# A graph convolution and a Mamba block on one core: rows of B and C by broadcasting transfers, and a loop written out

### What does this kernel compute?

```python
x = x + (adj @ (layernorm(x) @ gnn_W) + gnn_bias)
h = layernorm(x) @ W_fc1.T + b_fc1                     # 512
u, z = split(h @ W_in.T)                               # 1024 each
u = silu(causal_conv4(u) + conv_b)
dt, B, C = split(u @ W_xproj.T, [32, 48])              # 32, 16, 16 per token
delta = softplus(dt @ W_dt.T + b_dt)
# for every token t, channel d, state n (16 states):
#   H = exp(delta * -exp(A_log)) * H + delta * u * B[t, n]
#   y[t, d] = sum over n of H * C[t, n]
x = x + ((y + u * D) * silu(z)) @ W_out.T @ W_fc2.T + b_fc2
```

### What was edited?

Four things are changed at once.

- The loop over the chunks is written out in the programs of all five engines; the semaphore targets become constants.
- The folded bias: DVE sums `W_in * b_fc1` over the four blocks of 128 rows, so that 16 one-column matmuls stay of 64.
- The rows of B and C are stored to DRAM (`rows`, 32 KB) by a transfer that ACT issues, and come back in eight transfers per chunk, each of two pairs of states to all 128 partitions (512 KB). The split, the spreading matmuls and the copies are gone. `tensor_work` counts the slots of these transfers (`BURST`) as filled by 1.5 more, which places less of the graph product there.
- The projections of z (the gate) come later, two of them after the x projection, and the SiLU of z is taken one chunk later than that of u.

```diff
-G_U, G_C, G_Z = (2, 3, 5, 7), (4, 6, 8, 10), (9, 11, 12, 13)
-G_XP = 14
+G_U, G_C, G_Z = (2, 3, 5, 7), (4, 6, 8, 9), (10, 11, 13, 14)
+G_XP = 12
+BURST = (57, 58, 59, 60, 61, 62, 63, 0)
...
-AT_Z = (28, 31, 33, 35)
+AT_Z = (32, 34, 49, 50)
-AT_SILU = 37
-AT_XP = 43
-AT_XD = 47
-AT_SPLIT = 48
+AT_SILU = 33
+AT_XP = 41
+AT_XD = 45
-AT_DT = (50, 51, 13, 16)
+AT_DT = (46, 47, 13, 16)
...
-BC_SEQ = sorted([(np_ + 56 + 3 * w, w, np_) for np_ in range(PAIRS) for w in range(2)])
+BC_SEQ = sorted([(np_ + 56 + 2 * w, w, np_) for np_ in range(0, PAIRS, 2) for w in range(2)])
...
-    w += 0.5 * sum(at % SLOTS == i for at in BC_AT)
+    w += 1.5 * (i in BURST)
...
                 if i == AT_XD:
                     act.wait_ge(p_mm, count(s, h, GROUPS, G_XP + 1))
-                    act.activation(xd[:, :], m_bank[in_bank(G_XP)][:, 0:T], ACT.Copy).then_inc(xd_read, 1)
+                    act.activation(xd[:, :], m_bank[in_bank(G_XP)][0:2 * R, 0:T], ACT.Copy).then_inc(xd_read, 1)
+                    act.wait_ge(xd_read, count(s, h, 1, 1))
+                    act.dma_start(rows[h], xd[0:R, :]).then_inc(rows_stored, 16)
...
-            def read_bc(s, h, n):
+            def spread_bc(s, h, n):
+                _, w, np_ = BC_SEQ[n]
+                if n == 0:
+                    act.wait_ge(rows_stored, count(s, h, 16, 16))
                 if not (isinstance(s, int) and s == 0 and h == 0):
-                    act.wait_ge([bx_done, pr_done][w], count(s, h, SLOTS, np_ + 1 - PAIRS))
-                act.wait_ge(p_mm, count(s, h, GROUPS, G_BC + n + 1))
-                act.activation(bc[:, w, np_, :], m_bank[in_bank(G_BC + n)][:, :], ACT.Copy).then_inc(bc_done, 1)
+                    act.wait_ge([bx_done, pr_done][w], count(s, h, SLOTS, np_ + 2 - PAIRS))
+                first = w * NS + 2 * np_
+                src = rows[h, first:first + 4, :].rearrange("n t -> (n t)").unsqueeze(0).to_broadcast([P, 4 * T])
+                act.dma_start(bc[:, w, np_:np_ + 2, :].rearrange("p n t -> p (n t)"),
+                              src).then_inc([b_landed, c_landed][w][np_ // 2], 16)
...
-            with act.Fori(1, n_sup - 1) as s:
+            for s in range(1, n_sup - 1):
                 iteration(s)
...
+            for k in range(DMT):
+                by = cols[:, C_B1 + k:C_B1 + k + 1]
+                if k == 0:
+                    dve.tensor_scalar(wsum, win[:, k, :], by, None, ALU.mult).then_inc(bias_sum, 1)
+                else:
+                    dve.wait_ge(bias_sum, k)
+                    dve.scalar_tensor_tensor(wsum, win[:, k, :], by, wsum, ALU.mult, ALU.add).then_inc(bias_sum, 1)
...
+                    pe.wait_ge(bias_sum, DMT)
                     for e in range(2 * E):
-                        for k in range(DMT):
-                            ins = pe.matmul(dst[:, e:e + 1], win[:, k, e * P:(e + 1) * P],
-                                            cols[:, C_B1 + k:C_B1 + k + 1], start=(k == 0), stop=(k == DMT - 1))
+                        ins = pe.matmul(dst[:, e:e + 1], wsum[:, e * P:(e + 1) * P], one[:, :], start=True, stop=True)
```

More of the change, by code:

```diff
@@ L8 @@
 F32 = mybir.dt.float32
-BF16 = mybir.dt.bfloat16
 ALU = mybir.AluOpType
@@ L51 @@
 G_MEAN, G_VAR = 0, 1
-G_U, G_C, G_Z = (2, 3, 5, 7), (4, 6, 8, 10), (9, 11, 12, 13)
-G_XP = 14
-G_BC = G_XP + 1
-GROUPS = G_BC + 2 * PAIRS
+G_U, G_C, G_Z = (2, 3, 5, 7), (4, 6, 8, 9), (10, 11, 13, 14)
+G_XP = 12
+GROUPS = G_Z[-1] + 1
+BURST = (57, 58, 59, 60, 61, 62, 63, 0)
 def in_bank(n):
-    return 0 if n in (G_MEAN, G_VAR) else (n + (n < G_BC)) % 2
+    return 0 if n in (G_MEAN, G_VAR) else (n + 1) % 2
 DT_BANK = (0, 1, 1, 0)
@@ L84 @@
 AT_C = (20, 24, 27, 30)
-AT_Z = (28, 31, 33, 35)
+AT_Z = (32, 34, 49, 50)
 AT_UREAD = (18, 21, 24, 27)
 AT_CREAD = (22, 26, 29, 32)
-AT_ZREAD = (30, 33, 35, 36)
-AT_SILU = 37
-AT_XP = 43
-AT_XD = 47
-AT_SPLIT = 48
-AT_DT = (50, 51, 13, 16)
[L96 to L99, removed]
-BC_SEQ = sorted([(np_ + 56 + 3 * w, w, np_) for np_ in range(PAIRS) for w in range(2)])
[L103 to L109, removed]
+AT_ZREAD = (36, 37, 51, 53)
+AT_SILU = 33
+AT_XP = 41
+AT_XD = 45
+AT_DT = (46, 47, 13, 16)
+AT_DTREAD = (47, 48, 14, 17)
+AT_SP = (48, 3, 15, 24)
+AT_FIX = (51, 6, 18, 35)
+AT_ADD = (53, 8, 20, 37)
+BC_SEQ = sorted([(np_ + 56 + 2 * w, w, np_) for np_ in range(0, PAIRS, 2) for w in range(2)])
 def count(s, h, per, n):
@@ L173, in graph_mamba_program @@
 def graph_mamba_program(nc, adj_g, x_tok, x_fm, gnn_w, w_fc1, w_in_t, w_out, w_fc2_t, w_xp_t, w_dt_t,
-                        columns, ident_in, pick_in, behind_in, support, out):
+                        columns, ident_in, support, rows, out):
     n_sup = adj_g.shape[0] // 2
@@ L208, in graph_mamba_program @@
         ysb = sb("ysb", [P, E, T])
-        xd = sb("xd", [P, T])
-        xr1, xr2 = xc[:, 0, :], xc[:, 1, :]
-        xs = sb("xs", [P, T], BF16)
+        xd = sb("xd", [2 * R, T])
         spa = sb("spa", [P, 2 * T])
@@ L223, in graph_mamba_program @@
         wo = sb("wo", [P, E, F])
-        wxp = sb("wxp", [P, E, P])
-        wdt = sb("wdt", [P, DI])
+        wxp = sb("wxp", [P, E, 2 * R])
+        wdt = sb("wdt", [2 * R, DI])
         cols = sb("cols", [P, C_ALL])
@@ L231, in graph_mamba_program @@
         ones = sb("ones", [P, P])
-        pick = sb("pick", [96, R], BF16)
-        behind = sb("behind", [P, 2])
         eps = sb("eps", [P, 1])
@@ L243, in graph_mamba_program @@
         wout = bx[:, :, :].rearrange("p a t -> p (a t)").rearrange("p (k e) -> p k e", k=DMT)
+        wsum = du[:, :, :].rearrange("p e t -> p (e t)")
         wg = pr[:, 0, :].rearrange("p (f o) -> p f o", f=FH)
@@ L275, in graph_mamba_program @@
         s_stored = [sem("s_stored0"), sem("s_stored1")]
+        bias_sum = sem("bias_sum")
         fold_mm = sem("fold_mm")
@@ L283, in graph_mamba_program @@
         dt_mm = sem("dt_mm")
-        bc_done = sem("bc_done")
+        rows_stored = sem("rows_stored")
+        b_landed = [sem(f"b_landed{n}") for n in range(PAIRS // 2)]
+        c_landed = [sem(f"c_landed{n}") for n in range(PAIRS // 2)]
         ln_xc = sem("ln_xc")
@@ L295, in graph_mamba_program @@
         z_raw = sem("z_raw")
-        silu_done = sem("silu_done")
+        u_silu = sem("u_silu")
+        z_silu = sem("z_silu")
         xd_read = sem("xd_read")
-        split = sem("split")
         x_read = sem("x_read")
@@ L322, in graph_mamba_program @@
         o_stored = sem("o_stored")
-        SP_SMALL, SP_BIG = 7 * 16, 6 * 16
-        SPLITS = 7
+        SP_SMALL, SP_BIG = 5 * 16, 6 * 16
         FOLDS = FH * 4 + E // 2 + 1
@@ L346, in _ @@
             load_x(1, 1, None)
-            sp.dma_start(pick[:, :], pick_in).then_inc(w_small, 16)
-            sp.dma_start(behind[:, :], behind_in).then_inc(w_small, 16)
             sp.dma_start(wxp[:, :, :], w_xp_t).then_inc(w_small, 16)
-            sp.dma_start(wdt[P - R:P, :], w_dt_t).then_inc(w_small, 16)
+            sp.dma_start(wdt[R:2 * R, :], w_dt_t).then_inc(w_small, 16)
             load_x(2, 0, 1)
@@ L419, in _ @@
             iteration(0, first=True)
-            with sp.Fori(1, n_sup - 1) as s:
+            for s in range(1, n_sup - 1):
                 iteration(s)
@@ L453, in unit_pair @@
                 if d == 0:
-                    pool.wait_ge(bc_done, count(s, h, 2 * PAIRS, bc_ready(np_ + 1, 0)))
+                    pool.wait_ge(b_landed[np_ // 2], count(s, h, 16, 16))
                 if not (isinstance(s, int) and count(s, h, SLOTS, i) < BX_RING):
@@ L483, in pieces @@
                     copy(head, tail).then_inc(u_hist, 1)
[L484 to L487, removed]
                 softplus(s, h, 0, i)
@@ L538, in _ @@
             iteration(0)
-            with pool.Fori(1, n_sup - 1) as s:
+            for s in range(1, n_sup - 1):
                 iteration(s)
@@ L685, in pieces, with silu_u, silu_z @@
                 softplus(s, h, 0, i)
+            def silu_u(s, h):
+                act.wait_ge(u_conv, count(s, h, E, E))
+                uu = u[:, h, :, :].rearrange("p a t -> p (a t)")
+                act.activation(uu, uu, ACT.Silu).then_inc(u_silu, 1)
+            def silu_z(s, h):
+                act.wait_ge(z_raw, count(s, h, E, E))
+                zz = z[:, h, :, :].rearrange("p a t -> p (a t)")
+                act.activation(zz, zz, ACT.Silu).then_inc(z_silu, 1)
             def read_dt(s, h, g, i):
@@ L734, in copy_y @@
                 act.activation(ysb[:, d, :], y_bank[:, 0:T], ACT.Copy).then_inc(y_copied, 1)
-            def read_bc(s, h, n):
-                np_, w = BC_ORDER[n]
+            def spread_bc(s, h, n):
+                _, w, np_ = BC_SEQ[n]
+                if n == 0:
+                    act.wait_ge(rows_stored, count(s, h, 16, 16))
                 if not (isinstance(s, int) and s == 0 and h == 0):
-                    act.wait_ge([bx_done, pr_done][w], count(s, h, SLOTS, np_ + 1 - PAIRS))
-                act.wait_ge(p_mm, count(s, h, GROUPS, G_BC + n + 1))
```

(85 more changed lines are left out.)

### Where does the old version spend its time?

The page is one execution under the profiler, slowest core; times in us unless marked ns, Lnnn a source line. Parts: engine busy times, 40 slices in busy tenths (PEclk is TensorE's granted clock), DMA queues, the critical chain, the costliest instruction groups (busy, mean ns, idle before and its releaser), DMA issues.

```text
span 4632.5 us, 86842 instructions
## 1 busy us (share of the span) xinstructions
PE 4277.5 (92%) x22400; PEld 3631.8 (78%) x22400; DVE 4027.3 (87%) x5008; ACT 3542.9 (76%) x9516; POOL 3961.4 (86%) x3339
## 2 busy tenths in 40 slices
PE   7989999999999999999999999999999999999974
PEld 6878888787888878788887878878787887878753
DVE  6029999898998989899998989989898998989998
ACT  2048888787887878788787878878787887878885
POOL 1039999898998989899998989989898998989997
PEclk9899999999999999999999999999999999999976
DMA  6444333344443334343343444333343433334300
GB/s 238 146 151 144 125 126 124 111 151 133 137 133 113 129 113 151 129 142 129 112 130 115 151 127 144 128 110 127 120 148 127 142 128 115 124 124 146 107 1 5
DMA packets 311098, 585.84 MB, mean 126 GB/s; under 512 B 34736, under 2 KB 34992, under 8 KB 309968
## 3 DMA queue, kind: packets, MB, share of 16 engines
q1 hardware_dynamic: 310480, 578.99, 38.1%
HBM read 562.08 MB, written 16.78 MB: 125 GB/s over the span
## 4 chain that ended last, share of the span: by engine, by line
POOL 39%; PE 25%; issue 20%; DVE 8%; ACT 6%; POOLq 1%; DMA 1%; DVEq 0%; ACTq 0%; SPq 0%
POOL bx L460 30%; PE g L1065 8%; DVE hx L864 4%; PE m L1166 4%; PE y L1085 3%; PE m L1193 3%; POOL pr L475 3%; ACT bc L742 3%; POOL delta L495 2%; PE m L1118 2%; ACT hx L608 2%; POOL bx L467 1%; POOL du L501 1%; DVE pr L873 1%; POOL delta L498 1%
## 5 line engine op out<-in xcount | busy, mean ns | idle before, releaser
L864 DVE TENSOR_TENSOR_SCAN hx<-hx,bx 128x512 f32<-128x512 f32 x2048 | 2495.5, 1219 | 167.3 <-ACT hx L608 138.6
L460 POOL TENSOR_TENSOR bx<-du,bc 128x1024 f32<-128x1024 f32 x1024 | 2429.4, 2372 | 64.6 <-DVE hx L864 34.4
L1065 PE MATMUL g<-adj_sb,sup_sb 128*128 128x256 f32 x8192 | 1940.2, 382 | 1.9 <-DVE x1n L853 1.1
L608 ACT ACTIVATE hx<-delta,a_neg 128x256 f32<-128x256 f32 x4096 | 1789.8, 469 | 66.1
L1065 PEld LDWEIGHTS g<-adj_sb,sup_sb 128*128 128x128 f32 x8192 | 1511.3, 192 | 207.0 <-issue 20.6
L873 DVE TENSOR_TENSOR pr<-hx,bc 128x512 f32<-128x512 f32 x2048 | 1376.7, 672 | 125.6 <-PE y L1085 124.6
L1085 PE MATMUL y<-ident,pr 128*128 128x128 f32 x5632 | 781.6, 282 | 149.7 <-POOL pr L475 80.1
L1085 PEld LDWEIGHTS y<-ident,pr 128*128 128x128 f32 x5632 | 683.6, 146 | 253.5 <-issue 96.3
L475 POOL TENSOR_TENSOR pr<-pr 128x512 f32<-128x512 f32 x640 | 813.9, 1272 | 3.0 <-issue 3.0
L604 ACT ACTIVATE state<-hx 128x2 f32<-128x2 f32 x2044 | 336.9, 165 | 459.8 <-DVE pr L873 440.4
L1193 PE MATMUL m<-xc,wc 128*128 128x256 f32 x2048 | 486.0, 380 | 2.8 <-ACT uraw L644 2.8
(11 more groups left out here) (97 smaller groups left out, 3330.6 us busy)
## 6 DMA issues: line engine op xcount, KB each, us to landing
adj_sb<-adj_g SPq DMA_DIRECT2D x1024, 256.0 KB, 2.8
sup_sb<-support SPq DMA_DIRECT2D x1024, 256.0 KB, 3.3
delta<-x_tok SPq DMA_DIRECT2D x16, 512.0 KB, 3.7
support<-ysb SPq DMA_DIRECT2D x16, 512.0 KB, 2.9
xin<-x_fm SPq DMA_DIRECT2D x32, 256.0 KB, 2.6
out<-ob SPq DMA_DIRECT2D x32, 256.0 KB, 2.0
bc<-w_in_t SPq DMA_DIRECT2D x2, 2048.0 KB, 11.9
bx<-w_out SPq DMA_DIRECT2D x2, 1024.0 KB, 10.2
```

What stands on the lines that cost most here:

```text
L460: pool.tensor_tensor(bx[:, k:k + 2, :].rearrange("p s (a t) -> p (s a) t", a=2), v, bc[:, 0, np_:np_ + 2, :].rearrange("p s (a t) -> p (s ...
L608: ins = act.activation(hx_bank[i % HX_RING][:, a * T:(a + 1) * T], delta[:, d, :], ACT.Exp, scale=a_neg[:, n:n + 1])
L864: dve.tensor_tensor_scan(hx, hx, bx[:, i % BX_RING, :], 0.0, ALU.mult, ALU.add).then_inc(scan_done, 1)
L1065: ins = pe.matmul(g_bank[:, f * T:(f + 1) * T], sup_sb[:, r % RING, kt % KL * F + f * P:kt % KL * F + (f + 1) * P], adj_sb[:, r % RING, kt ...
```

### How fast was the old version?

| | |
|---|---|
| time, median of 3 | 4628.81 us (4627.37 to 4629.73) |
| the profiled execution: its time, its span | 4634.34 us, 4632.5 us |
| mean granted clock of PE, share of full speed | 0.966 |
| busy: PE, DVE, POOL, ACT | 4277.5, 4027.3, 3961.4, 3542.9 us |
| moved by DMA | 585.84 MB, a mean of 126 GB/s |
| first and last scan start | 318.6 and 4615.8 us |

### Faster or slower?

The edit saved 2.3% of the run time.

The kernel takes 4523.68 us (median of 3, 4518.05 to 4529.65) against 4628.81 us: the ratio is 0.977, with a 95% interval of 0.9751 to 0.9789, so 105 us less. That lies in the range, 66 us above the forecast 4458 us.

The account below looks back on a forecast made before the run. DVE, POOL and PE, all near full, were taken to bound the steady part by holding each other up. 4629 less 75 (jumps), 16 (bias sum) and 110 (rows of B and C), plus 30 (transfers), gave 4458 us, range 4370 to 4560.

Parts of the forecast that it names:

- the 13 jumps back: Loop over the chunks: each of 13 jumps back costs its chunk 5 to 6 us, about 75 us in all.
- the stretch that was read: The 16 us around one jump: DVE busy for only 8.73 us, against 14.64 us in an undisturbed stretch.
- the bias sum: ACT's 22.6 us wait for 64 one-column matmuls: sixteen take a quarter, DVE makes the sums, about 16 us gained.
- the engines' time that the split, the spreading matmuls and the copies had needed: Rows of B and C: POOL's 88 us plus about 25 us of scan waits for ACT, together about 110 us gained.
- POOL's wait inside the chunks: POOL's wait before subtracting the split parts: 88 us inside the chunks, claimed to be on the path.
- the new transfers: 4 MB per chunk want some 28 us at about 150 GB/s, burst slots last 17; charged 1 us per chunk, 30.
- the lighter graph product makes room: Burst slots: less graph product there makes room for part of the new transfers, so only 1 us per chunk is charged.
- The strongest way to slower: Rows land late or starve the graph product, 8 to 10 us per chunk, some 290 us, ending near 4720; slower 0.11.

### Why the prediction held its range and missed its sum

The main cause of the gain is the loop. With the loop written out and nothing else changed, the kernel took 4521.77 us beside 4627.83 for the kernel before, as much as the whole change gave (ratio 0.9768 against 0.977); with the whole change but the loop put back it took 4613.01 us.

- The prediction took 75 us for the 13 jumps back, by what DVE lost in the 16 us around one of them. The mechanism is right and the term too small: a chunk with a jump took 139.9 us, one without 131.5, so 109 us for 13. After the 5.14 us in which PE stood at a jump, its granted clock was 0.50, and a part of this delay came after the stretch that was read: over whole chunks DVE was idle for 15.6 us with a jump and 8.0 without, 7.6 us more, where the stretch that was read showed 5.9.
- It took 16 us for the bias sum, a quarter of ACT's wait being left. That was right in kind and a little small: the sum, added to the written-out loop, brought the first scan forward from 318.7 to 297.1 us.
- It took 110 us for the engines' time that the split, the spreading matmuls and the copies had needed, of which 88 us were to be POOL's wait inside the chunks. This step failed: that POOL's wait lies on the path was read off the wait, not off what would come in its place. With the loop written out and only that work taken from POOL (and the steps that go with it from ACT), the kernel became slower, 0.9864 of the kernel before against 0.9768 with the loop written out alone. Now a product of POOL ran ahead of a DVE instruction that took 1.97 us in place of 0.74; PE stood 3.9 us in place of 2.7 ahead of the next chunk's mean, and its clock was at 0.50 behind that in 26 of 27 chunks, mostly for some 7 us, against 16 of 27, mostly for some 3 us. When the new transfers moved a quarter of their bytes, so that most of the freed time could show, the kernel took 0.9626, which is 41 us below the written-out loop with the bias sum (0.9714 - 0.9626 = 0.0088 of 4629); 9 us of them lie at the start. With a quarter of the bytes still moving, the freed time thus showed some 40 us and not 110.
- It charged 30 us for the new transfers. Three quarters of their bytes alone cost 67 us (4523.68 against 4456.34): in the burst the queues were at a share of 1.04 with 399 GB/s, and PE waited 95.7 us for the graph's loads and POOL 79.9 us for B. That the burst would be too much for the queues by bandwidth was right, though the limit was higher than taken: the prediction gave them about 150 GB/s beside the 182 that moved already and so reckoned 28 us for a chunk's transfers; these had landed 22 us after the first was issued (median). That the lighter graph product makes room was right as well, and it bears more than was said: with the graph product not thinned out there the kernel took 4671.6 us.
- So the transfers, forecast to bring 80 us net (110 less 30), cost about 26 us together with the later gate projections, from which no run parts them, and that took back what the bias sum gave; the jumps, worth 34 us more than forecast (109 against 75), made up for part of this. That the time lay in the range is in part luck: a term too favourable by some 106 us was offset by two that were too small, and the range reached 102 us above the forecast.
- The strongest way to slower, a graph product starved by the burst, was named rightly. The lighter graph product in the slots of the burst kept it off: without that, chunks took 137.1 us in place of 132, and the end was 148 us later. How much of this is the queues and how much PE's own added work in these slots was not separated.

The Trainium skill's page "DMA: Bandwidth & Descriptors", section "Specifications", gives 435 GB/s as the ceiling of the fabric and about 358 GB/s for one core's HBM. The trace of this program, on one core, passes the second in the burst, with 399 GB/s over 16 us, and stays below the first; here many packets read the same 32 KB.

### What carries over to other kernels?

Count a loop's jumps before anything else where a chunk's body is long: compare the interval of a chunk with a jump to one without, not the stretch in which an engine stands, as the clock and the order of work prolong it. A wait of a nearly full engine is not the gain of its removal when three engines hold each other; take the work away from it in one run, and see what waits next and which instructions of two engines now fall together. Work moved from the engines to the DMA queues is paid in the slots in which the queues are already busy, so where the work that needs other loads is placed can matter more than the transfers themselves (here 148 us against 67).

### What did the runs show of the hardware?

- A jump back in the loop had PE stand for 5.3 us on average (68.9 us in 13) with nothing that the profile shows to wait for, and cost the chunk 8.4 us.
- At the same place of the chunk PE's clock was granted at 0.50 after stands of 2.7 us in 16 of 27 chunks, mostly for some 3 us, and after stands of 3.9 us in 26 of 27, mostly for some 7 us. In the same kernel with the same stands, chunks took 130.7 us where it stayed at 1.00 and 131.6 where it was low for some 3 us.
- A DVE instruction of 128x512 elements (`spw`, from SBUF to SBUF) took 0.74 us ahead of a product of POOL, which was then stretched from 2.36 to 2.81 us, and 1.97 us when POOL's product had started first; all 28 and 65 long ones of two traces ended 0.55 us behind POOL's instruction.
- One broadcasting transfer of 512 KB took 8.0 us to land in the median, beside the graph's loads of 256 KB at 3.0 and 3.6 us, and the queues reached 399 GB/s.
